# Moving a scratch table in SBUF and issuing three late stores from GpSimd in a sparse attention layer

### What is the reference?

```python
mask = adj.astype(jnp.float32) + jnp.eye(n, dtype=jnp.float32)
q = (h @ Wq.T + bq).reshape(n, N_HEADS, D_K)
k = (h @ Wk.T + bk).reshape(n, N_HEADS, D_K)
v = (h @ Wv.T + bv).reshape(n, N_HEADS, D_K)
scores = jnp.einsum('nhd,mhd->hnm', q, k) / jnp.sqrt(jnp.float32(D_K))
scores = jnp.where(mask[None, :, :] == 0, jnp.float32(-1000000000.0), scores)
attn = jax.nn.softmax(scores, axis=-1)
ctx = jnp.einsum('hnm,mhd->nhd', attn, v).reshape(n, D_MODEL)
attn_out = ctx @ Wo.T + bo
h1 = _layer_norm(h + attn_out, ln1_g, ln1_b)
ff = jax.nn.relu(h1 @ W1.T + b1) @ W2.T + b2
h2 = _layer_norm(h1 + ff, ln2_g, ln2_b)
```

### What was edited?

`past`, `diag` and `rnd` get other places in the common scratch memory: `past` moves to where the records (`rec`) will be written, and the wait for the last table product moves from the middle of decoding to just ahead of the two operations that write the records. The three late stores are issued by GpSimd, after its last scatter has landed and the cells are loaded, with a semaphore of their own; SyncE, ScalarE and GpSimd wait for it at the stage's end.

```diff
-        past = room[0:T - 1, 8 * WIDE:8 * WIDE + 1 + IMAX]
-        diag = room[0:T, 9 * WIDE + IMAX:9 * WIDE + IMAX + T]
-        rnd = room[:, 9 * WIDE + IMAX + T:9 * WIDE + IMAX + T + IMAX // NB]
+        past = room[0:T - 1, 16 * WIDE:16 * WIDE + 1 + IMAX]
+        diag = room[0:T, 8 * WIDE:8 * WIDE + T]
+        rnd = room[:, 9 * WIDE:9 * WIDE + IMAX // NB]
         rec = room[:, 16 * WIDE:16 * WIDE + REC * W // CK].bitcast(I32).rearrange("p (w r) -> p w r", r=REC)
...
-        bits_out = sem("bits_out")
+        late_out = sem("late_out")
...
+        stored = lambda b: 16 * sum(g % 2 == b and g != NG - 2 for g in range(NG))
...
@@ block.sync, and the same at the end of block.scalar
             for b in range(2):
-                sp.wait_ge(q_out[b], 16 * NG // 2)
-                sp.wait_ge(kv_out[b], 16 * NG // 2)
-            sp.wait_ge(bits_out, 16)
+                sp.wait_ge(q_out[b], stored(b))
+                sp.wait_ge(kv_out[b], stored(b))
@@ block.gpsimd
             for n in range(NG):
                 scatter(n)
             pool.wait_ge(scattered, 16 * T)
+
+            pool.wait_ge(cells_in, 32)
+            pool.wait_ge(bits_done, T)
+            pool.dma_start(kv_tab[:, KVW:KVX].bitcast(I32).rearrange("(p b) f -> p b f", b=B),
+                           bits[:, :, :, :].rearrange("p b t n -> p b (t n)")).then_inc(late_out, 16)
+            pool.wait_ge(q_done, (NG - 1) * CD)
+            pool.dma_start(*q_rows(NG - 2)).then_inc(late_out, 16)
+            pool.wait_ge(kv_done, (NG - 1) * 2 * TG)
+            pool.dma_start(*kv_rows(NG - 2)).then_inc(late_out, 16)
+            pool.wait_ge(late_out, 16 * 3)
@@ block.scalar, group(g)
-                if g == NG - 1:
-
-                    act.wait_ge(cells_in, 32)
-                    act.dma_start(kv_tab[:, KVW:KVX].bitcast(I32).rearrange("(p b) f -> p b f", b=B),
-                                  bits[:, :, :, :].rearrange("p b t n -> p b (t n)")).then_inc(bits_out, 16)
-                    act.dma_start(*q_rows(g - 1)).then_inc(q_out[(g - 1) % 2], 16)
-                    act.dma_start(*kv_rows(g - 1)).then_inc(kv_out[(g - 1) % 2], 16)
@@ block.scalar, end
-            act.wait_ge(bits_out, 16)
+            act.wait_ge(late_out, 16 * 3)
@@ block.vector, decode
-                dve.wait_ge(tile_sum, 2 * len(TILES))
                 do(dve.tensor_tensor(z0, iota_item[:, CELL + 1:WIDE + 1], begun[:, CELL:], ALU.subtract))
...
+                dve.wait_ge(tile_sum, 2 * len(TILES))
                 do(dve.tensor_scalar(part(REC_K), pairs_of(z1), -1.0, None, op0=ALU.add))
```

More of the change, by code:

```diff
@@ L420, in _ @@
             for b in range(2):
-                act.wait_ge(q_out[b], 16 * NG // 2)
-                act.wait_ge(kv_out[b], 16 * NG // 2)
-            act.wait_ge(bits_out, 16)
+                act.wait_ge(q_out[b], stored(b))
+                act.wait_ge(kv_out[b], stored(b))
+            act.wait_ge(late_out, 16 * 3)
             act.wait_ge(counted, 1)
```

### Where does the old version spend its time?

One profiled execution on the slowest core, in us unless ns is written; L12 is line 12 of the kernel. 1 busy time (PEld: TensorE's weight loads), 2 busy tenths in 40 slices (PEclk: granted clock), 3 DMA queues, 4 the chain that ended last, 5 costly groups with the idle time before them and its releaser, 6 DMA issues. The chain is left out here.

```text
span 2033.5 us, 53808 instructions
## 1 busy us (share of the span) xinstructions
PE 1897.5 (93%) x17562; PEld 1579.4 (78%) x17562; DVE 1298.8 (64%) x3153; ACT 957.1 (47%) x2209; POOL 468.9 (23%) x582
## 2 busy tenths in 40 slices
PE   5999994599999999999999579999999999999997
PEld 4777763377777777777777468888888888888886
DVE  6998856367777777777777555555555555555453
ACT  3222223377777877778777533333323232332222
POOL 0244240344444444444444200000000000000000
PEclk9999997699999999999999789999999999999999
DMA  9999946798887898877776201100000000000000
GB/s 369 389 400 387 364 133 241 258 321 265 276 268 238 254 287 264 253 241 235 238 213 196 59 22 32 32 32 31 31 28 28 27 30 31 30 22 31 31 10 21
DMA packets 178258, 336.57 MB, mean 166 GB/s; under 512 B 52979, under 2 KB 115827, under 8 KB 169504
## 3 DMA queue, kind: packets, MB, share of 16 engines
q0 software_dynamic: 50272, 145.94, 22.6%
q1 hardware_dynamic: 104656, 148.79, 21.2%
q10 hardware_dynamic: 23280, 41.21, 5.7%
HBM read 327.67 MB, written 60.10 MB: 191 GB/s over the span
## 5 line engine op out<-in xcount | busy, mean ns | idle before, releaser
L789 POOL DMA_INDIRECT kv<-kv_tab,att_rec x334 | 339.0, 1015 | 329.8 <-PE att_o_ps L884 135.6
L1192 PE MATMUL ff_hid_ps<-ff_hT,ff_high 128*128 128x256 f32 x2048 | 371.5, 283 | 1.7 <-DVE ff_hT L1341 1.7
L1270 ACT ACTIVATE it_tile<-ff_hid_ps,ff_b 128x256 f32<-128x256 f32 x256 | 107.4, 471 | 477.2 <-PE ff_hid_ps L1192 477.2
L1192 PEld LDWEIGHTS ff_hid_ps<-ff_hT,ff_high 128*128 128x128 f32 x2048 | 321.2, 189 | 9.5 <-DVE ff_hT L1341 2.1
L1208 PE MATMUL ff_w_ps<-ff_high,ff_hid 128*128 128x512 f32 x1024 | 323.1, 396 | 0.0
L912 ACT ACTIVATE att_kT<-att_tr_ps 128x512 f32<-128x512 f32 x330 | 200.6, 608 | 192.4 <-PE att_tr_ps L837 192.4
L1192 PE MATMUL ff_hid_ps<-ff_hT,rest_w1T 128*128 128x256 f32 x1024 | 288.5, 282 | 0.0
L1389 DVE TENSOR_TENSOR ff_hid<-it_tile,ff_hid 128x512 fp32r<-128x512 f32 x128 | 88.5, 692 | 287.1 <-ACT ff_hid L1273 281.8
L837 PE MATMUL att_tr_ps<-att_ident,kv 128*128 128x128 f32 x1320 | 218.1, 289 | 56.5 <-DMA kv<-kv_tab,att_rec 53.2
L925 ACT ACTIVATE att_s<-att_s_ps,att_negm 128x256 f32<-128x256 f32 x652 | 259.0, 508 | 0.0
L989 DVE TENSOR_REDUCE att_gmax<-att_s_ps 128x4 f32<-128x1024 f32 x164 | 200.6, 1223 | 70.9 <-ACT att_s L925 48.3
(11 more groups left out here) (200 smaller groups left out, 2582.2 us busy)
## 6 DMA issues: line engine op xcount, KB each, us to landing
qkv_adj<-in_adj_tab SPq DMA_DIRECT2D x64, 1024.0 KB, 9.6
att_qT<-q_tab SPq DMA_DIRECT2D x165, 128.0 KB
ctx_items<-att_orun SPq DMA_DIRECT2D x162, 130.0 KB
kv_tab<-qkv_kv ACTq DMA_DIRECT2D x7, 2056.0 KB, 26.5
ff_cx<-ctx_items SPq DMA_DIRECT2D x64, 130.0 KB, 2.7
qkv_x<-in_xT ACTq DMA_DIRECT2D x8, 1024.0 KB, 15.4
q_tab<-qkv_q ACTq DMA_DIRECT2D x8, 1024.0 KB, 28.3
it_reset<-in_x SPq DMA_DIRECT2D x16, 512.0 KB, 3.4
```

The source lines that it names most:

```text
L789: return pool.indirect_dma_start(out=out, out_offset=None, in_=src, in_offset=bass.IndirectOffsetOnAxis(ap=index.bitcast(U32), axis=0), ** ...
L1192: mm = pe.matmul(hid_ps[:, n % 2, j * RF:(j + 1) * RF], part(1, k)[:, i, f * P:(f + 1) * P], hT[l][:, i, :], start=(i, l, k) == todo[0], s ...
L1270: ins = act.activation(raw[n % 2][:, cols], hid_ps[:, n % 2, cols], ACT.Relu, bias=b1[:, f:f + 1])
```

### What were the times without the change?

| what | value |
|---|---|
| median time of 3 runs | 2035.13 us (2032.29 to 2037.93) |
| the profiled execution's own time | 2035.24 us |
| its span | 2033.5 us |
| busy over the span: TensorE, VectorE, ScalarE, GpSimd | 93%, 64%, 47%, 23% |
| TensorE busy and granted clock, 275 to 300 us | 25.00 of 25.00 us, 1.00 |
| the same, 300 to 325 us | 19.03 of 25.00 us, 0.80 |
| the same, 325 to 350 us | 7.88 of 25.00 us, 0.71 |
| VectorE busy, 300 to 325 us | 11.09 of 25.00 us |
| first load of a record in the attention stage | issued at 360.47 us |

### Faster or slower?

New time over old: 0.9942, so faster.

The changed kernel takes 2023.97 us (median of 5 runs, 2022.21 to 2026.87) against 2035.43 us for the kernel before in the same comparison; the ratio is 0.9942, 95% interval 0.9927 to 0.9958. The profiled execution has a span of 2022.2 us (2033.5 before).

The account below looks back on a forecast made before the run. The prediction had the first stage bound by its slowest engine and last transfer: decoding's 13.25 us wait goes, but the DMA burst ends near 349.5 instead of 358.5, so about 9 us come off, giving 2026.5 us, range 2020 to 2037.

Parts of the forecast that it names:

- The wait of 13.25 us in decoding: VectorE's decoding, first stage: without its wait for TensorE's last table product, the record store is issued near 342.5 instead of 355.79.
- Holding the two chains against each other: First stage's end: record store landing near 348 to 350, DMA burst ending near 349.5; of 13 us, 9 remain.
- the prediction's first step: VectorE's decoding in the first stage: the change takes out the 13.25 us wait, so the record store goes near 342.5.
- TensorE's pause and slow clock: First stage: TensorE gains 6 us of pause and about 3 us of slow clock; ScalarE's last kv store near 324.3, not 333.6.
- The record store falling into the burst: First stage's end: the record store now falls into the DMA burst and lands near 348 to 350.
- The way to the other side: GpSimd's late stores: issue by the run, 4,096 for the adjacency, ends the stage near 370, kernel 2045 us; slower: 0.13.
- Nothing in the later stages changes: Stages after the first: no change there, so about 9 us come off the whole time.
- The forecast of 8.6 us: Whole kernel: about 9 us off, 2026.5 us expected, all from the first stage's end.

### Why was the prediction nearly right, and what it left out?

**The main cause** of the 11.5 us gained (2035.43 to 2023.97 us) is that TensorE no longer waits for one read by ScalarE. In the kernel before, ScalarE issued three stores (9.8 us) ahead of reading the second product of the `past` table; TensorE could not write the next one, stood still for 5.97 us and then ran its products at half clock for some 7 us (a pair in 2.04 us instead of 1.12; granted clock 0.50 from 308 to 314 us, where the changed kernel has 1.00). ScalarE's last kv store came 8 to 9 us later for it, and with it the burst (this store and the loads of weights and vectors behind it, 9 MB). TensorE's last table product came later too, and with it VectorE's decoding, which waits for that product, and its record store. Three runs show it. With only that read put ahead of the stores, which stay on ScalarE, the kernel takes 2025.36 us, ratio 0.9944 (0.9928 to 0.9961). With only the stores moved to GpSimd it takes 2025.23 us, 0.9951 (0.9934 to 0.9969). With only the table moved and decoding freed of its wait it takes 2036.13 us, 0.9992 (0.9979 to 1.0005).

**The wait of 13.25 us in decoding is not worth 13 us.** The prediction took it out first, had the record store at 342.5 us (measured 342.86), and then let only 9 us of it through, because the burst would end at 349.5 us (measured 351.5). Holding the two chains against each other was the step that gave the right size. What it did not draw is that TensorE's pause holds up both chains. Once the pause is gone, decoding's wait shrinks by itself: with the stores on GpSimd alone from 13.25 to 4.77 us, with the read alone put ahead to 4.59 us. The record store then lands at 350.2 and 351.0 us, within 1 us of the burst's end. So the prediction's first step, taking the wait out, adds nothing that the runs show. Moving the table and the wait alone changes nothing clear of the noise, and leaving them out costs nothing that the traces show: with the stores on GpSimd alone the stage's tail, from the load of the cells to the next stage's first load, is 57.7 us, with both parts 57.8 and 58.5.

**TensorE's pause and slow clock** were put at 6 and 3 us, and that is what they measure. TensorE's way from its last bias product ahead of the pause to the first one behind it took 18.2 us before (298.13 to 316.30), and between the same two products 9.1 us after (299.08 to 308.16): 9.1 us less, of which 5.97 are the pause and 3.1 the clock. From the load of the cells to the last kv store it was 39.2 us before and 30.7 us after, 8.5 us less.

**The record store falling into the burst** was foreseen to land at 348 to 350 us; it took 6.1 us instead of 3.5 and was there at 349.0. With the table alone moved it took 7.8 us. What the prediction put at nothing is the other side of it, what the burst pays. Where the record store falls into the burst, the burst takes 25.5 us (table alone moved), 26.1 and 26.9 us (changed kernel), and where it comes later 24.8 to 25.2 us. In the changed kernel the burst is the last to end, so some 1 us is lost there, about as much as the record store wins by no longer being last. That the record store is what lengthens the burst is read from these traces side by side; no run tested it.

**The way to the other side** was that GpSimd would issue the stores by the run, 4,096 of them for the packed adjacency, priced at 32 times the 0.59 us of a small transfer (19 us) and more, with the stage's end near 370 us. It issued them in 1.72, 1.01 and 0.82 us while VectorE decoded, and they landed after 12.2, 13.2 and 18.4 us, by 319.5 us, long before ScalarE and SyncE came to their waits for them. The Trainium skill, page "DMA: Bandwidth & Descriptors", section "SWDGE vs HWDGE vs iDMA", states that GpSimd builds its descriptors in software and that VectorE's two-port mode locks it out of the memory in which the rings lie. By that the issues could have been slowed. No row shows in which mode VectorE ran, but the longest issue is 1.72 us, so here any such hold was shorter than that.

**"Nothing in the later stages changes" was the step that missed.** Of the 11.3 us between the two first traces 8.3 lie in the stage's tail, and 3.5 in the first 36 us of the attention stage, where TensorE reached full clock 8 us after its first product instead of some 22 (together 11.8; the start was 0.4 us later and the rest of the attention 0.4 longer, the feed-forward part 0.3 shorter). The granted clock was 0.66 from 370 to 372 us and 1.00 from 372 to 374 us in the changed kernel, and 0.50 up to 392 us and 0.66 from 392 to 394 us before. In seven traces the opening is 34.8 to 36.3 us in the three with the pause and 32.0 to 35.0 us in four without, on average 35.8 and 33.5; a fifth without it, with extra products ahead of the stage, has 35.3. So by these few traces some 2 us of the gain lie there. They vary from one execution to the next, the two groups overlap, and why the clock rises later in the kernels with the pause stays open: TensorE is idle for 38 to 39 us ahead of its first product in all seven. The forecast of 8.6 us is the tail alone, and that was measured as 8.3 us.

Which chain ends the stage can be read from the traces: the next stage's first load is issued 1.0 to 1.2 us after the latest end. In the kernel before that is the record store (359.3 us, the burst 358.4, ScalarE's clearing 355.8), in the changed kernel the burst (351.5, the record store 349.0, the clearing 348.5). What stays open is what a kernel would take whose burst comes early while decoding keeps its full wait; no run separates the two chains in that direction.

### What carries over to other kernels?

When a stage ends with a barrier, write down when each engine's chain and the last transfer end. A wait of 13 us on one chain is worth only what the others leave, here at most 0.9 us. Then ask whether one cause stands behind several chains: here one late read by ScalarE held up TensorE, and through it both, so removing it moved both ends, by 8 to 9 us. Before work is moved to another engine, look at what stands behind it in the queue: one read put ahead of the three issues gave what moving them to GpSimd gave.

### What did the runs show of the hardware?

- Three transfers of 2, 1 and 2 MB issued one after the other by ScalarE, the first two while its store of the last group's q was in flight (296.23 to 301.0 us), held it for 0.62, 6.92 and 2.16 us. The same three issued by GpSimd, all while that q store was in flight, held it for 1.72, 1.01 and 0.82 us.
- TensorE's granted clock at the start of the attention stage, after 38 to 39 us of idleness, is half (0.50; four transposes in 1.11 us). It rose to full after 7 to 8 us in the four traces without the pause, and after 19 to 23 us in the three with it. In three of the four it fell to half again some 4 to 7 us later (groups of four transposes back from 0.66 to 1.11 us, or eight in 1.88 us instead of 1.04), and with extra products put ahead of the stage it was full at 364.5 us and half again at 374.3. The Trainium skill, page "TensorE: Matmul & The Clock Gate", Part 1, states that the clock has two levels and that how busy TensorE was lately decides between them. The durations here show the two levels, and between several of the first groups of products TensorE is idle for 0.7 to 0.8 us; that the gaps hold the clock down was not tested.
